# Preparing a selective scan one batch element at a time, with split rests formed in PSUM and scan rows stored repeated in DRAM

## The chip, the cores and the metric

The program runs on one core of one Trainium2 chip. The metric is the device time of one execution in microseconds (us), lower is better. A core has TensorE (PE; its weight loads are PEld), VectorE (DVE), ScalarE (ACT), GpSimd (POOL) and SyncE (SP), whose queue issues nearly all DMAs here. Each engine runs its own program in order and waits on semaphores.

## The reference, cut to what matters

Input is `x` of 2 batch elements x 1024 positions x 128 features. Six sublayers follow one another, each a residual addition on the layer-normed `x`: a mixture of 8 experts with top 2 (gelu), causal attention with 16 heads, the gelu mixture again, a mixture with top 1 (relu), a selective scan, the relu mixture again. The change is in the scan:

```python
xn = rmsnorm(layernorm(x))
delta_lo, Bs, Cs = split(xn @ x_proj_w.T, [8, 72])
delta = softplus(delta_lo @ dt_proj_w.T + dt_proj_b)
# 32 chunks of 64 positions, each from h = 0; per step, for all chunks
h = exp(delta[..., None] * A) * h + delta[..., None] * B[:, None, :] * xn[..., None]
y = einsum('mdn,mn->md', h, C)
x = x + (y + layernorm(x) * D) @ out_proj_w.T
```

## The kernel before, in words

**Stages.** The plan is gelu mixture, attention, gelu mixture, relu mixture, scan, relu mixture. Positions are handled in 16 tiles of 128, or in four blocks `g` of 512: blocks 0 and 1 are batch element 0, blocks 2 and 3 are element 1. A mixture puts its rows in order of expert with indirect DMAs, works through 15 tiles for each batch element, stores the results, gathers them back and adds them to `x`. In the first relu mixture the adds of element 0 and the layer norm of its blocks come on DVE after the last tile of element 1 (`along` in `relu_tasks`); the adds of element 1 follow in `relu_mixture_vector`, and the rest is in the `scan_*` functions.

**Preparation of the scan** (`scan_tensor`, `scan_scalar`, `scan_vector`, `scan_pool`), all four blocks together: rms norm (`xr`), transposes to features x positions (`turn_rows`), low rank projection (`low_rank`), step sizes `dt` (`steps_of`, then softplus through Exp and Ln on ACT), `B` and `C` (`rows_b`), `u = dt * xn`, and the skip term with its output projection. `dt`, `u` and `b` are then each split into a sum of three bf16 parts: a cast, the rest (value minus part), a cast of the rest, and so on. `dt` and `u` are cast on ACT with rests on DVE; `b` is split on POOL.

**Rows in DRAM.** The scan multiplies through TensorE with 12 contraction rows: the products of parts that matter, for 2 batch elements. So the 3 parts are needed in 6 places: the first three, the first two, the first one (`RUNS`). The parts go to DRAM scratch, and SP fetches them in groups of steps: `fetch_inputs(k)` for `u` and `b` of 4 steps, `fetch_dt(k)` for the step sizes of 8 steps. The scratch holds each part once, so each fetch takes one DMA for each run.

**The steps** are 64, in units of 4. For a unit, TensorE spreads step sizes times decay weights over 16 banks (`spread_bank`) and ACT takes their exponentials (`decay_bank`) into one of two buffers `decayf`. At a step DVE (columns 0 to 1023) and POOL (1024 to 2047) multiply the state by the decay, and DVE adds the products of `u` and `b` that TensorE wrote (`inputs`, `add_input`). TensorE's order at step 0 is: spread of bank 16, half of the inputs of step 1, spreads of banks 17 and 18, the other half, then the output of step 0.

**Shared memory.** `uparts` and `bparts` lie in `decayf[1]`, the buffer of the second unit, and `dtparts` lies in the state buffers of steps 1 and 2. So ACT waits for `u_out` and `b_out`, the landing of the last stores of `u` and `b`, before its first exponential of the second unit (bank 16), and the first decay of the state waits for `dt_out`:

```python
            if q == 0 and u == 1:
                e.wait_ge(b_out, 16)
                e.wait_ge(u_out, 16 * 2)
```

TensorE has two banks for the spreads and may go two ahead of ACT, so the spread of bank 18 waits for that exponential, and what follows it in TensorE's order waits too.

Of the kernel before, what the change touches and what calls it, by code (L numbers as in the profile page):

```python
# [83 lines left out]
HANDED = 34  # L84
B2_STEPS = 9
# [3 lines left out]
def build(nc, t_in, scratch, out):  # L89
    with ExitStack() as ctx:  # L90
# [27 lines left out]
        identb = sb("identb", [P, P], BF16)  # L118
        maxima = sb("maxima", [P, ST_, HG, 2])
# [68 lines left out]
        zeros = at(8192, HT * D).rearrange("p (i d) -> p i d", d=D)  # L188
        b2w = at(9216, E * D)[0:NPART].rearrange("p (e d) -> p e d", d=D)
# [56 lines left out]
        zt, xd, soft, lof = [decayf[0][:, n * T:(n + 1) * T] for n in range(4)]  # L246
        xr = zt.rearrange("p (i d) -> p i d", d=D)
        loT = lof[0:RANK].rearrange("p (k t) -> p k t", k=4)
        uparts, bparts = [decayf[1][:, n * NPART * T // 2:(n + 1) * NPART * T // 2].bitcast(BF16).rearrange(
            "p (a n) -> p a n", a=NPART) for n in range(2)]  # L250
        urest = decayf[1][:, NPART * T:NPART * T + T]
        bfull = hsf[0]
# [109 lines left out]
        def relu_tasks(st, nxt):  # L362

            t = lambda w, g: (st, w, g)
            if st is relus[0]:
                before = []
                between = [(gelus[1], "gadd", 1)] + rows_of(st, 1) + [t(w, 1) for w in ROUTED]
                runs = ((0, NTL), (NTL, B * NTL))
                along = {5: [t("rweights", 0)], NTL + 5: [t("rweights", 1)]}
            else:  # L370
# [4 lines left out]
            along[B * NTL + 2] = [t("add", n) for n in range(HT)]  # L375
            if nxt:
                along[B * NTL + 2] += rows_of(nxt, 0)
# [10 lines left out]
            "zeroed", "lo_done", "loT_ready", "dt_done", "bc_done", "bf_ready", "cT_ready", "z_added", "z_ready",  # L388
            "exp_ready", "ln_ready", "dt_ready", "u_ready", "u_turned", "u_cast", "u_rest", "b_step", "b_split", "dt_cast", "dt_rest", "skip_done", "prep_done",
# [106 lines left out]
        def _(sp):  # L496
# [31 lines left out]

            def gelu_put(m, b, stores):
# [6 lines left out]
            clear(1)  # L536
            sp.dma_start(b2w.rearrange("p i d -> p (i d)"), t_in["b2"].partition_broadcast(NPART)).then_inc(bias_in, 16)
# [16 lines left out]
            for v in range(NU):  # L554
# [5 lines left out]
                for to, pad, turned in ((qT[v % 2], qpad, f"q_turned{v % 2}"), (kT[v % 3], kpad, f"k_turned{v % 2}")):  # L560
                    sp.dma_start_transpose(to.rearrange("p i a t -> p (i a) t"),
                                           pad[:, v % 2].rearrange("p i h c -> p (i h c)")).then_inc(AT[turned], 16)
            gelu_fetch(1, 0)
# [34 lines left out]
            if "scan" in stage_of:  # L598
                sp.wait_ge(apart_step, 5)
                sp.dma_start(scratch["ap"].rearrange("a d n -> d a n"), apart[:]).then_inc(stored, 16)  # L600
                sp.wait_ge(stored, 16)
                sp.wait_ge(SC["zeroed"], 2)
                for c0, na in RUNS:
                    for dg in range(DG):
                        for b in range(B):
                            r0 = KR * dg + 2 * c0 + b
                            sp.dma_start(aw[r0:r0 + 2 * na - 1:2, dg::DG, b * STATE:(b + 1) * STATE],
                                         scratch["ap"][NPART - na:NPART, dg::DG, :]).then_inc(aw_in, 16)

                def fetch_inputs(k):  # L610
                    for r in range(RG):
                        m2, hh = r // 2, r % 2
                        for c0, na in RUNS:
                            rows = slice(32 * r + 2 * c0, 32 * r + 2 * c0 + 2 * na)
                            for to, name, a0, landed in ((usf, "u", 0, u_in), (bsf, "b", NPART - na, b_in)):
                                of = scratch[name][m2, TI * k:TI * (k + 1), a0:a0 + na, :, hh, :]
                                sp.dma_start(to[k % 2][rows].rearrange("p (t n) -> p t n", t=TI),
                                             of.rearrange("t a b n -> (a b) t n")).then_inc(landed[k % 2], 16)

                def fetch_dt(k):  # L620
                    for dg in range(DG):
                        ng = len(range(dg, D, DG))
                        for c0, na in RUNS:
                            r0 = KR * dg + 2 * c0
                            sp.dma_start(dts[k % 2][r0:r0 + 2 * na, 0:ng, :],
                                         scratch["dt"][dg::DG, k, 0:2 * na, :].rearrange("g r n -> r g n")
                                         ).then_inc(dt_in[k % 2], 16)

                sp.wait_ge(SC["b_split"], NTB)
                sp.dma_start(scratch["b"].rearrange("m t a b h n -> (m t) a (b h n)"), bparts).then_inc(b_out, 16)  # L630
                sp.wait_ge(SC["dt_cast"], NPART * NTB)
                for c0, na in RUNS:
                    sp.dma_start(scratch["dt0"][:, 2 * c0:2 * c0 + 2 * na, :],
                                 dtparts[:, 0, 0:na].rearrange("p a b n -> p (a b) n")).then_inc(dt0_out, 16)
                sp.wait_ge(SC["u_cast"], NPART * NTB)
                for m2 in range(2):
                    sp.dma_start(scratch["u"][m2, 0:TI].rearrange("t a b h n -> t a (b h n)"),
# [1503 lines left out]
```

## Time and profile before

| | before |
|---|---|
| median of 3 runs | 1268.53 us (1263.01 to 1269.63) |
| the profiled execution | 1267.1 us |
| its span, first to last instruction | 1265.3 us |
| mean granted TensorE clock | 0.839 of full speed |
| busy: PE, DVE, ACT, POOL | 74%, 57%, 47%, 45% |

The shares are means over six stages. The stretch in question runs from the end of the first relu mixture, at about 774 us, to about 905 us. Times below are microseconds from the start of the span.

### The profile page before, as it was taken

What the parts mean: (1) busy time and instruction counts of PE and PEld (TensorE: products, weight loads), DVE (VectorE), ACT (ScalarE), POOL (GpSimd) and SP (SyncE); (2) the same over time, 40 slices, a digit from 0 to 9 for tenths busy, and PEclk for the clock granted to TensorE, in tenths of its full rate; (3) what the DMA queues carried; (4) which work ended last, traced back from release to release, by engine and by line L of the source; (5) the groups of instructions that cost most, each with busy time, mean ns of one, the idle gap of its engine ahead of it and who ended that gap; (6) DMA issues with size and microseconds to landing.
All of it is one profiled execution on the core that took longest, in us unless ns stands there. A gap on an engine that the chain in (4) does not pass through costs nothing. (4 is left out here: it accounts for less than half of the span.)

```text
span 1265.3 us, 27378 instructions
## 1 busy us (share of the span) xinstructions
PE 930.6 (74%) x9784; PEld 610.5 (48%) x9784; DVE 718.5 (57%) x1912; ACT 593.4 (47%) x1262; POOL 572.0 (45%) x571
## 2 busy tenths in 40 slices
PE   2789825588888887779987554637888888884893
PEld 2689702122222223368974433325666666653572
DVE  5341466677788873323222525565788787885332
ACT  1255601266666667255653222465566565631241
POOL 1475153733333311404416272333788787881322
PEclk9999855589999997689988677856889787876897
DMA  6542031012111200033313111033111111011232
GB/s 228 156 130 66 26 74 33 1 34 35 34 34 35 35 1 1 25 123 90 92 39 86 38 54 47 4 129 83 41 40 40 41 39 35 27 35 49 62 86 70
DMA packets 118808, 72.69 MB, mean 57 GB/s; under 512 B 56332, under 2 KB 113428, under 8 KB 117783
## 3 DMA queue, kind: packets, MB, share of 16 engines
q1 hardware_dynamic: 112535, 58.36, 17.4%
q0 software_dynamic: 6144, 12.60, 3.4%
q8 instruction: 82, 1.34, 0.4%
q14 instruction: 47, 0.39, 0.1%
HBM read 37.06 MB, written 25.48 MB: 49 GB/s over the span
## 5 line engine op out<-in xcount | busy, mean ns | idle before, releaser
L1606 POOL TENSOR_TENSOR arena<-arena 128x512 f32<-128x512 f32 x126 | 215.0, 1724 | 88.3 <-ACT arena L1329 37.8
L1329 ACT ACTIVATE arena<-ps 128x512 f32<-128x512 f32 x256 | 143.5, 596 | 109.6 <-PE ps L1024 103.1
L1281 ACT ACTIVATE arena<-ps 128x1024 f32<-128x1024 f32 (+1 forms) x192 | 148.3, 810 | 86.1 <-PE ps L929 82.6
L1989 DVE TENSOR_TENSOR arena<-arena,ps 128x1024 f32<-128x1024 f32 x189 | 154.4, 859 | 18.6 <-PE ps L1037 17.6
L914 PE MATMUL ps<-arena 64*128 64x512 bf16 (+3 forms) x384 | 109.0, 361 | 60.4 <-issue 23.2
L1923 DVE CUSTOM_DVE_ANT_0 arena<-ps,arena 128x512 f32<-128x512 f32 (+3 forms) x256 | 112.1, 488 | 50.5 <-PE ps L914 48.9
L1530 POOL TENSOR_SCALAR_AFFINE_SELECT arena<-arena 128x512 f32<-128x512 f32 x64 | 41.0, 641 | 187.7 <-ACT arena L1281 187.2
L914 PEld LDWEIGHTS ps<-arena 64*128 64x128 bf16 x384 | 28.1, 95 | 182.1 <-DVE maxima L1923 90.8
L799 PE MATMUL ps<-arena 128*128 128x128 f32 x736 | 102.8, 285 | 14.0 <-ACT arena L1211 10.7
L808 PE MATMUL ps<-arena 128*128 x736 | 100.9, 281 | 5.1 <-ACT arena L1225 5.1
L1635 POOL DMA_INDIRECT xs_rows<-xn,gslot_of x64 | 62.2, 971 | 91.1 <-DVE gslot_of L1792 58.5
L799 PEld LDWEIGHTS ps<-arena 128*128 128x128 f32 x736 | 93.4, 199 | 18.8 <-ACT arena L1211 13.9
L1642 POOL DMA_INDIRECT arena<-ys_rows,gslot_of x64 | 61.8, 966 | 74.7 <-DMA ys_rows<-arena 56.1
L808 PEld LDWEIGHTS ps<-arena 128*128 128x128 f32 x736 | 92.1, 196 | 7.1 <-issue 6.8
L944 PE MATMUL ps<-arena 128*32 128x512 f32 (+3 forms) x768 | 89.5, 540 | 7.2 <-POOL arena L1530 7.2
L2001 DVE TENSOR_TENSOR arena<-arena 128x1024 f32<-128x1024 f32 x63 | 77.7, 1234 | 28.9 <-ACT arena L1329 28.9
L1926 DVE TENSOR_REDUCE maxima<-ps 128x1 f32<-128x512 f32 x128 | 81.1, 684 | 22.6 <-PE ps L914 21.3
L1872 DVE COPY arena<-arena 128x512 f32 x68 | 33.3, 491 | 100.0 <-PE ps L799 92.3
L1052 PE MATMUL ps<-arena 128*32 128x128 f32 x2048 | 86.3, 321 | 0.1
L929 PE MATMUL ps<-arena 64*128 64x512 bf16 (+3 forms) x384 | 82.7, 351 | 4.4 <-ACT arena L1281 4.4
L1225 ACT ACTIVATE arena<-ps 128x512 f32<-128x512 f32 x92 | 55.1, 599 | 41.4 <-PE ps L799 41.3
L1666 POOL DMA_INDIRECT arena<-ys_rows,slot_of x32 | 30.4, 951 | 95.8 <-DMA ys_rows<-arena 87.3
(236 smaller groups left out, 1686.3 us busy)
## 6 DMA issues: line engine op xcount, KB each, us to landing
arena<-xs_rows SPq DMA_DIRECT2D x8, 512.0 KB, 5.4
ys_rows<-arena SPq DMA_DIRECT2D x8, 512.0 KB, 3.4
ys_rows<-arena SPq DMA_DIRECT2D x8, 320.0 KB, 2.5
xs_rows<-arena SPq DMA_DIRECT2D x4, 512.0 KB, 7.2
arena<-up_dram SPq DMA_DIRECT2D x4, 512.0 KB, 7.7
arena<-dn_dram SPq DMA_DIRECT2D x4, 512.0 KB, 8.4
arena<-up_dram SPq DMA_DIRECT2D x2, 1024.0 KB, 6.3
arena<-dn_dram SPq DMA_DIRECT2D x2, 1024.0 KB, 8.8
```

What stands on the lines that cost most here:

```text
L799: mm = e.matmul(ps[:, n1 % 2, c * P:(c + 1) * P], gwup[:, n1 % 2, c * P:(c + 1) * P], gxT[:, n1 % 2, :], start=True, stop=True)
L808: mm = e.matmul(ps[:, 4 + n2 % 2, 0:P], ghT[:, n2 % 2, c * P:(c + 1) * P], wdn[:, bass.ds(ex, 1), c, :].rearrange("p e d -> p (e d)"), sta ...
L914: mm = e.matmul(ps[:, n % 2, m * w:(m + 1) * w], qT[vp][rows, i, h // HP, :], kT[v % 3][rows, 4 * half:4 * half + w // P, h // HP, :], sta ...
L929: mm = e.matmul(ps[:, 2 + 2 * pair + h, 0:w], kT[v % 3][rows, j, pair, :], qm[rows, vp, pair, half * 512 + q0:half * 512 + 512], start=Tru ...
L944: mm = e.matmul(ps[32 * h:32 * h + 32, 6 + half, q0:512], vpad[:, vp, j, h, :], probT[:, n % 2, h, 0:w], start=(j == 0), stop=(w == P), sk ...
L1052: mm = e.matmul(ps[32 * ml:32 * ml + 32, 6 + u % 2, 0:D], cz[:, u % 2, ml, (4 * mh + t4) * 32:(4 * mh + t4 + 1) * 32], hsf[t % 3][:, m * D ...
L1281: e.activation(probT[:, m % 2, 2 * pair:2 * pair + 2, 0:w], ps[:, 2 + 2 * pair:4 + 2 * pair, 0:w], ACT.Exp, scale=SCALE).then_inc(AT["exp_ ...
L1329: e.activation(to, ps[:, 4 + n % 2, :].rearrange("p (d m t) -> p t m d", d=DBK, t=TU), ACT.Exp, scale=-1.0).then_inc(SC["decay_ready"], 1)
L1606: e.tensor_tensor(hsf[t % 3][:, cols], decayf[u % 2][:, t4 * W + cols.start:t4 * W + cols.stop], hsf[(t - 1) % 3][:, cols], ALU.mult).then ...
L1923: ins = e.tensor_tensor_reduce(masked_s[n % 2][:, m * w:(m + 1) * w], of, causal[:, 4 * P - w:4 * P], 1.0, MASKED, ALU.add, ALU.max, to)
L1926: ins = e.tensor_reduce(to, of, AX.X, ALU.max)
L1989: e.tensor_tensor(to, to, of, ALU.add).then_inc(SC["added"], 1)
```

## The change

**Split by batch element.** The preparation of blocks 0 and 1 is done ahead of that of blocks 2 and 3 on every engine. The adds of element 0, its layer norm and its rms norm move ahead of the tiles of element 1 (`between`), and its `xr` between the last of those tiles. The adds and norm of element 1 move into `scan_vector`, behind the softplus of element 0. The absolute value in the softplus goes from DVE to ACT (`soft_size`), a Ln table load stands ahead (`log_set`), so that ACT loads a table eight times where it did four times.

**Rests in PSUM.** For `u` and `b`, TensorE adds minus the cast part onto the value in its PSUM bank (`b_rest`, `u_rest`, with `minus_b`, minus the identity). The casts then read PSUM, on ACT, and for `b` of element 1 on DVE. POOL does no split any more.

**First step sizes.** The step sizes of the first 8 steps are split on DVE (`dt_first`), apart from the other 56, and stored and fetched first.

**Rows repeated.** The scratch holds all 12 rows. A fetch of `u` or `b` is 4 DMAs where it was 12, a fetch of `dt` 2 where it was 30, and the decay weights come in 10 where they came in 60 (their rows are placed in DRAM during attention). The stores write each part as often as it is needed, 12 rows where there were 6, with three DMAs for each half of the chunks.

```diff
-                sp.dma_start(scratch["b"].rearrange("m t a b h n -> (m t) a (b h n)"), bparts).then_inc(b_out, 16)
...
-                sp.dma_start(scratch["dt"].rearrange("d k r n -> d (k r n)"),
-                             dtparts.rearrange("p k a b n -> p (k a b n)")).then_inc(dt_out, 16)
...
-                    sp.dma_start(scratch["u"][m2, TI:CHUNK].rearrange("t a b h n -> t a (b h n)"),
-                                 uparts[m2 * CHUNK + TI:(m2 + 1) * CHUNK]).then_inc(u_out, 16)
...
+                def store_rows(name, parts, t0, t1, landed):
+                    for m2 in range(2):
+                        for c0, na in RUNS:
+                            a0 = 0 if name == "u" else NPART - na
+                            sp.dma_start(scratch[name][m2, t0:t1, c0:c0 + na].rearrange("t a b h n -> t a (b h n)"),
+                                         parts[m2 * CHUNK + t0:m2 * CHUNK + t1, a0:a0 + na]).then_inc(landed, 16)
...
+                sp.wait_ge(SC["b_cast"], NPART * NTB)
+                store_rows("b", bparts, 0, TI, stored)
+                sp.wait_ge(SC["dt0_cast"], B)
...
+                fetch_rows(bsf, "b", 0, b_in)
+                sp.wait_ge(dt0_out, 16 * nr)
+                fetch_dt(0)
+                sp.wait_ge(SC["u_cast"], NPART * NTB)
+                store_rows("u", uparts, 0, TI, stored)
+                sp.wait_ge(stored, 16 * (1 + 6 * nr))
+                fetch_rows(usf, "u", 0, u_in)
                 sp.wait_ge(SC["dt_cast"], NPART * NTB)
                 for c0, na in RUNS:
...
+                    sp.dma_start(scratch["dt"][1:, :, 2 * c0:2 * c0 + 2 * na, :].rearrange("k d r n -> d k (r n)"),
+                                 dtparts[:, 1:, 0:na].rearrange("p k a b n -> p k (a b n)")).then_inc(dt_out, 16)
+                store_rows("u", uparts, TI, CHUNK, u_out)
+                store_rows("b", bparts, TI, CHUNK, b_out)
+                sp.wait_ge(u_out, 16 * 2 * nr)
+                sp.wait_ge(b_out, 16 * 2 * nr)
                 fetch_inputs(1)
...
             if q == 0 and u == 1:
-                e.wait_ge(b_out, 16)
-                e.wait_ge(u_out, 16 * 2)
+                e.wait_ge(b_out, 16 * 2 * len(RUNS))
+                e.wait_ge(u_out, 16 * 2 * len(RUNS))
...
+            def u_rest(a, g):
+                e.wait_ge(SC["u_cast"], U_CASTS.index((a, g)) + 1)
+                e.matmul(ps[:, g, :], minus_b[:], uparts[:, a, g * TB:(g + 1) * TB],
+                         start=False, stop=True, skip_group_check=True).then_inc(SC["u_rest"], 1)
```

**SP's queue.** Before, from the store of `b` to the first row fetch; the last stores of `u` (`60x6144 x2`, line 651) stand behind the 24 row fetches of which the last row here is the first:

```order
L630 DMA b_parts<-arena 128x6144 [waits scan_b_split]
L633 DMA dt_parts<-arena 128x768 [waits scan_dt_cast]
L633 DMA dt_parts<-arena 128x512
L633 DMA dt_parts<-arena 128x256
L637 DMA u_parts<-arena 4x6144 [waits scan_u_cast]
L637 DMA u_parts<-arena 4x6144
L641 DMA arena<-dt_parts 120x12x128 [waits dt0_out]
L643 DMA arena<-dt_parts 96x128
L645 DMA dt_parts<-arena 128x6144
L617 DMA arena<-u_parts 6x4x512 [waits stored,b_out]
```

In the change, the last stores, from those of `dt` to the second of `b`; four more of `b` follow, then the fetch that waits for them:

```order
L667 DMA dt_parts<-arena 128x7x768 [waits scan_dt_cast]
L667 DMA dt_parts<-arena 128x7x512
L667 DMA dt_parts<-arena 128x7x256
L647 DMA u_parts<-arena 60x6144
L647 DMA u_parts<-arena 60x4096
L647 DMA u_parts<-arena 60x2048
L647 DMA u_parts<-arena 60x6144
L647 DMA u_parts<-arena 60x4096
L647 DMA u_parts<-arena 60x2048
L647 DMA b_parts<-arena 60x6144
L647 DMA b_parts<-arena 60x4096
```

What stood as one DMA of 128 partitions for `b`, early, is now six of 60 partitions behind six of `u` and three of `dt`.

**ACT's start of the scan.** Before, from the Sqrt table to the first copy of `b`:

```order
L1184 ACT_TABLE_LOAD
L1184 ACTIVATE std<-mv,eps 128x4 [waits ln_var_ready] x4
L1363 ACTIVATE std<-veps 128x16 [waits scan_rms_ready]
L1366 COPY xnT<-ps 128x512 [waits scan_xr_turned] x2
L1370 COPY arena<-ps 8x512 [waits scan_lo_done]
L1366 COPY xnT<-ps 128x512 [waits scan_xr_turned]
L1370 COPY arena<-ps 8x512 [waits scan_lo_done]
L1366 COPY xnT<-ps 128x512 [waits scan_xr_turned]
L1370 COPY arena<-ps 8x512 [waits scan_lo_done] x2
L1379 COPY arena<-ps 128x512 [waits scan_bc_done]
```

In the change, from the Exp of element 0 to the Sqrt of the first block of element 1:

```order
L1473 ACTIVATE arena<-arena 128x512 [waits scan_z_ready] x2
L1481 ACT_TABLE_LOAD
L1481 ACTIVATE arena<-arena 128x512 [waits scan_exp_ready] x2
L1486 CAST arena<-ps 128x512 [waits scan_bc_done] x2
L1496 ACTIVATE arena<-ps,dskip 128x512 [waits scan_xn_turned] x2
L1492 COPY arena<-ps 64x2x256 [waits scan_bc_done] x2
L1486 CAST arena<-ps 128x512 [waits scan_b_rest,scan_bc_done] x2
L1507 CAST arena<-ps 128x512 [waits scan_u_turned] x2
L1486 CAST arena<-ps 128x512 [waits scan_b_rest,scan_bc_done] x2
L1276 ACT_TABLE_LOAD
L1276 ACTIVATE std<-mv,eps 128x4 [waits ln_var_ready]
```

The casts of element 0 have moved ahead of the Sqrt (`std<-mv`) on which the norm of element 1 waits.

**DVE around the adds of element 1.** Before, the last norm of element 0 and the adds:

```order
L1734 RECIPROCAL rstd<-std 128x4 [waits ln_var_ready,ln_std_ready]
L1738 COPY allvar<-mv 128x4 [waits rstd_ready]
L1739 COPY allrstd<-rstd 128x4
L1741 TENSOR_SCALAR xn<-x,mv,rstd 128x128 x4
L1845 SCALAR_TENSOR_TENSOR x<-arena,wtop,x 128x128 [waits rows_moved1] x8
L1717 BN_STATS stats<-x 128x6 [waits rt_added,ln_xn_ready]
```

In the change, from the sums of the softplus of element 0 to the same adds and what follows:

```order
L2181 SCALAR_TENSOR_TENSOR arena<-arena 128x512 [waits scan_z_added,scan_ln_ready] x2
L2187 TENSOR_TENSOR xnT<-arena,xnT 128x512 [waits scan_dt_ready,scan_bc_done] x2
L2161 CAST arena<-arena 128x128 [waits scan_dt_ready]
L2164 TENSOR_TENSOR arena<-arena 128x2x8x8 [waits chain]
L2161 CAST arena<-arena 128x128 [waits chain]
L2164 TENSOR_TENSOR arena<-arena 128x2x8x8 [waits chain]
L2161 CAST arena<-arena 128x128 [waits chain]
L1987 SCALAR_TENSOR_TENSOR x<-arena,wtop,x 128x128 [waits rows_moved1] x8
L1846 BN_STATS stats<-x 128x6 [waits rt_added,ln_xn_ready]
```

The adds (`x<-arena,wtop,x`) have moved behind nine instructions of element 0, of which the first two wait for the logarithms on ACT.

## Rows read from the trace of the kernel before

**Rows 1.** Windows: us, busy us by engine, clock, DMA share, GB/s

```profile
788.00:854.00 66.00, 30.07 (x152) 18.45 (x152) 42.39 (x99) 34.15 (x72) 19.61 (x20) 0.68 0.19 64
```

**Rows 2.** Timeline of DVE: start us, us, line, operation, idle before

```profile
788.10 2.19 DVE L1845 SCALAR_TENSOR_TENSOR x<-arena,wtop,x 128x128 f32<-128x128 f32 x8 [4.70 <-DMA arena<-ys_rows,slot_of]
798.27 4.29 DVE L2015 SCALAR_TENSOR_TENSOR arena<-xn,rstd,nw 128x128 f32<-128x128 f32 x16
863.90 2.42 DVE L1983 COPY arena<-ps 128x1024 f32<-128x1024 f32 x3 [9.01 <-PE ps L1037]
```

**Rows 3.** Timeline of PE, the same columns

```profile
773.48 0.71 PE L871 MATMUL ps<-arena 128*128 x4
799.47 2.17 PE L1066 MATMUL ps<-ident,arena 128*128 128x128 f32 x8 [25.28 <-DVE arena L2015]
869.05 0.61 PE L1024 MATMUL ps<-arena 120*128 120x64 bf16 x8 [2.73 <-ACT arena L1329]
```

**Rows 4.** Timeline of ACT, the same columns

```profile
854.18 9.77 ACT L1329 ACTIVATE arena<-ps 128x512 f32<-128x512 f32 x16
868.40 1.09 ACT L1329 ACTIVATE arena<-ps 128x512 f32<-128x512 f32 x2 [4.45 <-DMA u_parts<-arena]
```

**Rows 5.** Timeline of the SP queue's DMA issues, the same columns

```profile
832.93 0.34 SPq L630 DMA_DIRECT2D b_parts<-arena  x1
845.40 1.16 SPq L641 DMA_DIRECT2D arena<-dt_parts  x1
846.60 1.78 SPq L643 DMA_DIRECT2D arena<-dt_parts  x1
859.87 0.78 SPq L651 DMA_DIRECT2D u_parts<-arena  x2
876.17 9.88 SPq L625 DMA_DIRECT2D xn<-dt_parts  x30
```

**Rows 6.** Waits in the steps of the scan: us in total, times, longest

```profile
PE ps L1024 <- DMA xn<-dt_parts: 4.0, 1, 4.0
ACT arena L1329 <- DMA u_parts<-arena: 4.4, 1, 4.4
```

**Rows 7.** Timeline of DVE, first decay of three units of steps

```profile
883.83 1.23 DVE L2001 TENSOR_TENSOR arena<-arena 128x1024 f32<-128x1024 f32 x1 [2.36 <-ACT arena L1329]
904.77 1.23 DVE L2001 TENSOR_TENSOR arena<-arena 128x1024 f32<-128x1024 f32 x1 [2.33 <-ACT arena L1329]
921.04 1.23 DVE L2001 TENSOR_TENSOR arena<-arena 128x1024 f32<-128x1024 f32 x1 [1.94 <-ACT arena L1329]
```

**Rows 8.** DMA landing: the b store (KB, us), then line L651

```profile
b_parts<-arena SPq DMA_DIRECT2D x1, 1536.0 KB, 5.1
DMA to landing us min/median/max: 5.0/6.6/8.1
```

**Rows 9.** Windows around the b store and the u stores, columns of rows 1

```profile
834.00:836.00 2.00, 1.67 (x7) 1.27 (x8) 2.00 (x7) 0.97 (x3) 0.00 (x0) 0.50 0.94 393
860.00:867.00 7.00, 5.33 (x81) 3.87 (x80) 3.10 (x4) 3.64 (x7) 1.10 (x1) 0.50 0.81 212
```

**Rows 10.** Groups of the preparation: count, busy us, mean ns of one, idle before

```profile
L1066 PE MATMUL ps<-ident,arena 128*128 128x128 f32 x16 | 3.5, 361 | 25.3 <-DVE arena L2015 25.3
L1366 ACT COPY xnT<-ps 128x512 f32<-128x512 f32 x4 | 2.3, 587 | 4.2 <-PE ps L1066 4.2
L1071 PE MATMUL ps<-xnT,xpw 128*8 128x512 f32 x8 | 4.7, 671 | 0.0
L1076 PE MATMUL ps<-arena,dtw 8*128 8x512 f32 x8 | 4.5, 640 | 0.0
L2021 DVE TENSOR_SCALAR arena<-ps,dtb 128x512 f32<-128x512 f32 x4 | 3.0, 751 | 7.4 <-PE ps L1076 7.4
L1375 ACT ACT_TABLE_LOAD x1 | 1.3, 1283 | 0.0
L1375 ACT ACTIVATE arena<-arena 128x512 f32<-128x512 f32 x4 | 2.6, 642 | 0.0
```

More of the change, by code:

```diff
@@ L367, in relu_tasks @@
                 between = [(gelus[1], "gadd", 1)] + rows_of(st, 1) + [t(w, 1) for w in ROUTED]
+                between += [t("add", n) for n in range(HT)] + rows_of(nxt, 0) + [(nxt, "rms", 0)]
                 runs = ((0, NTL), (NTL, B * NTL))
                 along = {5: [t("rweights", 0)], NTL + 5: [t("rweights", 1)]}
+                along.update({NTL + 6 + n: [(nxt, "xr", n)] for n in range(HT)})
             else:
@@ L610, in fetch_inputs @@
[L610 to L618, printed above, removed]
@@ new lines, in turn_norm, with skip @@
+            def turn_norm(g):
+                if g >= 2:
+                    e.wait_ge(SC["cT_ready"], g - 1)
+                e.wait_ge(LN["xn_ready"], stage_of["scan"]["norm"] + g + 1)
+                for j in range(TPB):
+                    mm = e.transpose(ps[:, xd_bank(g), j * P:(j + 1) * P], xn[:, TPB * g + j, :], ident[:])
+                mm.then_inc(SC["xn_turned"], 1)
+            def skip(g):
+                e.wait_ge(SC["xd_ready"], g + 1)
+                if g >= 2:
+                    e.wait_ge(SC["cT_ready"], g + 1)
+                for i in range(TPB * g, TPB * (g + 1)):
+                    mm = e.matmul(ps[:, 6 + g % 2, i % TPB * P:(i % TPB + 1) * P], xd[:, i * P:(i + 1) * P], opw[:],
+                                  start=True, stop=True)
+                mm.then_inc(SC["skip_done"], 1)
@@ L1181, in task_scalar @@
         def task_scalar(e, st, what, g):
-            if what == "stats":
+            if what == "rms":
+                e.wait_ge(SC["rms_ready"], g + 1)
+                half = slice(g * HT, (g + 1) * HT)
+                e.activation(std[:, half], veps[:, half], ACT.Sqrt).then_inc(SC["rms_std"], 1)
+            elif what == "stats":
                 e.wait_ge(LN["var_ready"], st["norm"] + g + 1)
@@ L1359, in scan_scalar @@
         def scan_scalar(e):
[L1360 to L1363 removed]
+            st = stage_of["scan"]
             def rows_copy(g):
@@ new lines, in scan_vector @@
+                z_add(0)
+                z_add(1)
+                dt_sum(0)
+                dt_sum(1)
+                u_product(0)
+                u_product(1)
+                dt_first(0)
+                add_half(relus[0])
+                task_vector(st, "stats", 2)
+                task_vector(st, "norm", 2)
+                task_vector(st, "stats", 3)
+                task_vector(st, "norm", 3)
+                task_vector(st, "rms", 1)
+                for i in range(HT, NT):
+                    task_vector(st, "xr", i)
```

464 lines of the change are left out of this document (281 added, 183 removed).

## The prediction

> **What bounds the kernel now.** I read the windows of the stage first, then the timelines of DVE, PE and ACT through it, then the SP queue, the waits in the steps, and the groups of the preparation for prices.
>
> The preparation fills most of 788 to 854 us, where no engine is busy throughout: DVE, the busiest, for 42.4 of 66 us, at a mean TensorE clock of 0.68 [rows 1]. It is a chain of short instructions with hand-overs. It begins at 788.10, when the gathered rows of element 1 have landed and DVE adds them, although element 0 was complete long before; `xr` starts at 798.27 and the first state is copied at 863.90 [rows 2]. TensorE ended its last tile at 774.2 and sat idle for 25.3 us [rows 3]. So there is room to start earlier.
>
> The first step is not what the steps wait for, though. ACT starts the exponentials of the first unit at 854.18, then stops, and starts those of the second at 868.40, released by the landing of the `u` stores, after 4.45 us of waiting [rows 4]. TensorE's third spread of step 0 starts behind that, at 869.05, after a wait on ACT [rows 3]; half the inputs of step 1 stand behind it in its order. So the moment that sets the rest of the kernel is the landing of the last stores out of `decayf[1]`: call it the **restart**, 868.4. Those stores are issued at 859.87, behind 24 row fetches [rows 5].
>
> A second stall follows: TensorE waits 4.0 us for the second fetch of `dt` [rows 6], which SP issues in 30 DMAs from 876.17 to 886.05 [rows 5]. From the first decay of unit 1 to that of unit 2 is 20.94 us, from there to unit 3 it is 16.27 us, so the stall costs 4.7 us [rows 7].
>
> **The change, part by part.** *Element 0's adds, norm and `xr`* go into stretches where DVE waits for tiles; the eight `xr` cost 0.27 us each (4.29 over 16, rows 2), 2.1 us if none were hidden. They end before 774 and bear on nothing but the chain below. I take 0.
>
> *First chain.* It starts at 774.2. From the groups, a block or table each [rows 10]: transposes 0.87 (3.5 over 4 blocks), copy 0.59, two low-rank products at 1.17, two step products at 1.12, add 0.75, absolute value 0.6 (as the copy), Exp table 1.28, two Exp at 0.64, Ln table 1.28, two Ln at 0.64, sum 0.75. That is 13.3, and with 1.0 for some ten hand-overs 14.3 us: to 788.5. Two products for `u` (0.75 each) and five small instructions for the first step sizes (1.3, an estimate) bring DVE to 791.3. Only then does it add element 1, whose rows landed at 788.1: 3.2 us late.
>
> *Norm of element 1.* From those adds to `xr` it took 10.2 us [rows 2]. In ACT's new order twelve casts and copies of element 0 (7.1 us at 0.59) and a Sqrt table stand between the second Ln (787.5) and the first Sqrt; with about 1 us of waits the Sqrt comes at 797, while its input is there at 795. So 2 us more: 791.3 + 10.2 + 2.0 = 803.5, and eight `xr` end at 805.7.
>
> *Second chain.* TensorE's transposes wait 0.7 us for the skip copies: 806.4 + 14.3 = 820.7. First step sizes 1.3, products 1.5, the last two casts of `b` 1.2: 824.7. The casts of `dt` and `u` follow on ACT until about 830 and are not last. The additions in PSUM that replace DVE's rests are bf16 products of 512 columns; no such row is here, but they lie between nothing and 1.17 us (the f32 one), and a cast precedes and follows each, so all of them together add 0 to 3 us. I take 0. POOL's split of `b` (19.6 us busy in rows 1) was early already; leaving it out saves nothing.
>
> *SP's queue.* From 824.7: six stores of `b` (0.35 each, after the 0.39 of line 651 and the 0.34 of line 630) 2.1, three of the first `dt` 1.2, four row fetches 1.3, the `dt` fetch 2.9 (1.16 + 1.78, rows 5), six stores of `u` 2.1, their landing 2, four fetches 1.3. Sum 12.9: the remaining stores of `dt`, `u` and `b` are issued from 837.6, where before `u` went at 859.9. The decay weights, early in this queue, are out of the way in either case.
>
> *The stores.* What stands last now is 7/8 of `dt`, 12 rows of 256 bytes for 128 partitions and 7 groups, 2.75 MB, then `u` and `b` with 60 steps of two halves, 6 rows of 4096 bytes: 2.95 MB each. Before, 1.47 MB of `u` were what the restart waited for. So the bytes ahead of the restart are 8.65 MB. The price is in two rows: the store of `b`, from all 128 partitions, moved at 393 GB/s; those of `u`, from 60 partitions at a time, moved 1.48 MB in the 7 us from 860 to 867, at 212 GB/s, with the DMA engines busy for 0.81 of it [rows 9]. The landing of the former, 5.1 us, is 4.0 of transfer and 1.1 fixed; the latter landed 5.0 and 8.1 us after issue [rows 8]. The new stores of `u` and `b` have 60 partitions in each DMA, one half after the other, so I take 212 for them: 5.90 MB in 27.8 us (15.0 at 393). For `dt`, 128 partitions but pieces of 512 to 1536 bytes, between 7.0 (393) and 13.0 (212); nearer to the former by its partitions, 8.5.
>
> The rule in the Trainium skill that speaks against this part (SBUF — State Buffer, section "Door 1: The DMA port swizzle") says that partitions 0 to 63 reach 8 of the 16 ports, and that two DMAs on the two halves gained only 6% over one. By half of its 436 GB/s, 5.90 MB would take 27.1 us, an estimate, and the total would be 0.7 us lower; the trace's 212 agrees with it.
>
> So the restart comes at 837.6 + 1.1 + 8.5 + 27.8 = 875.0, which is 6.6 us later than before, although the first step can start about 19 us earlier: the `dt` fetch lands near 834, and a table load and 9.77 us of exponentials [rows 4] end near 845. That gain has nowhere to go.
>
> *Behind the restart.* The second `dt` fetch is 2 DMAs behind 8; at 0.3 us and 2.9 us it is issued within 5.5 us of the restart and lands some 4 us later, well before bank 32 is asked for 15.4 us after it (868.4 to 883.8). The 4.7 us stall goes. Later fetches are waited for nowhere in the rows, so their smaller number is worth 0. Stores of weights and zeros during earlier stages go into a waiting queue: 0, at most 1 us.
>
> **The sum.** 6.6 later, 4.7 saved: +1.9 on the profiled execution's 1267.1 (span 1265.3), 1269.0. The median of the runs is 1.4 above the profiled one, so 1270.4; I say 1270. Bounds: the issue at 834.5 (casts and hand-overs cheaper) to 841; `dt` 7.0 to 13.0; `u` and `b` 15.0 to 27.8; stall saved 0 to 4.7. All low, the restart is at 857.6 and the median near 1253; all high, at 882.9 and, with the stall kept, near 1283.
>
> **The rivals.** *Faster: the stores run at the full rate.* The 212 may come from the row fetches that ran beside the first of the `u` stores, not from the 60 partitions. Then 8.65 MB at 393 take 22.0: restart 860.7, 7.7 earlier, total 12.4 less, 1256. For it: the fetches were in that window, and the share was 0.81, not 0.94. Against: most of them were over before 862, and the two stores together did no better than 212.
>
> *Slower: a cold TensorE stretches both chains.* Step products ran at the full level of the clock, but the mean was 0.68 [rows 1], and in the new order TensorE waits between small pieces. At the lower level (1.2 GHz) the 5.45 us of each chain's TensorE terms could double: up to 10.9 us, stores issued at 848.5, total up to 1281. It decides from about 4.5 us on. For it: two chains instead of one, with idle stretches in the second. Against: the first now follows the tiles without the 25.3 us of idling.
>
> *The early start does nothing because the store is not waited for*: excluded by the wait on `u_out` and `b_out` in the code and its 4.45 us.
>
> **How the numbers follow.** A median within 0.5%, 6.3 us, is about what a measurement of this kernel can't tell from no change. The forecast, stores at half rate and issue near 838, I give 0.55, with 1263 to 1276 as its own range; the faster rival 0.26; the slower 0.17; 0.02 for what I don't see. The forecast's tails about cancel. Faster 0.26, same 0.55, slower 0.19. The range leaves out a tenth at each end: 1253 to 1280.
>
> **What would show it.** Right: the first state copy near 846; then an ACT wait of about 29 us on the stores of `u` or `b`, ending near 875; DMA near 212 GB/s through it; no TensorE wait for `dt` behind it; DVE's adds of element 1 at about 791. Wrong: a restart before 866 (rate or chain), or TensorE at the lower clock through the second chain with stores issued after 842.

## The result and the profile after

| | before | changed |
|---|---|---|
| median, 33 runs each | 1263.34 us (1256.08 to 1273.35) | 1272.24 us (1266.31 to 1283.0) |
| span of the profiled execution | 1265.3 us | 1274.0 us |
| mean granted TensorE clock in it | 0.839 | 0.835 |

The ratio is 1.0072, with a 95% interval of 1.0057 to 1.0087: the change costs 0.72%, or 9 us. The forecast was no clear change (+0.15% of the profiled execution), with 0.19 for slower by over 0.5%. Its 1270 us lies near the median of 1272, but it was reckoned from 1268.5, the median of three runs, where 33 give 1263.3. So that nearness is in part luck: what is to be compared is the difference of the two kernels, +1.9 us said and +8.9 measured.

Windows of the changed kernel, columns as in [rows 1]: the two chains of the preparation, the wait of the spreads, the first unit, and the wait before the restart.

```profile
774.00:788.00 14.00, 11.03 (x51) 5.71 (x51) 3.86 (x7) 10.72 (x18) 7.81 (x8) 1.00 0.29 73
788.00:829.00 41.00, 25.84 (x106) 15.98 (x106) 28.42 (x93) 31.89 (x69) 0.00 (x0) 0.75 0.04 6
829.00:844.00 15.00, 5.07 (x78) 4.30 (x79) 0.00 (x0) 5.74 (x10) 0.00 (x0) 0.61 0.38 90
844.00:851.00 7.00, 5.67 (x95) 4.42 (x92) 2.19 (x3) 4.25 (x8) 0.00 (x0) 0.50 1.02 363
851.00:879.00 28.00, 0.24 (x5) 0.08 (x2) 2.68 (x3) 0.00 (x0) 3.51 (x2) 0.50 0.88 221
```

The new order works: the first chain follows the tiles with the clock at full, and by 829 all preparation is done. But from 851 to 879 all engines together are busy for 6.5 us, while the DMA engines move 221 GB/s. That is the wait the prediction spoke of. The rows that answer to [rows 2, 3, 4, 7]: timelines of DVE, then of PE and of ACT.

```profile
785.93 1.29 DVE L2181 SCALAR_TENSOR_TENSOR arena<-arena 128x512 f32<-128x512 f32 x2 [5.15 <-ACT arena L1481]
789.66 2.18 DVE L1987 SCALAR_TENSOR_TENSOR x<-arena,wtop,x 128x128 f32<-128x128 f32 x8
802.21 2.19 DVE L1884 SCALAR_TENSOR_TENSOR arena<-xn,rstd,nw 128x128 f32<-128x128 f32 x8
817.39 1.29 DVE L2181 SCALAR_TENSOR_TENSOR arena<-arena 128x512 f32<-128x512 f32 x2 [0.38 <-ACT arena L1481]
821.24 1.28 DVE L2170 CAST arena<-ps 128x512 bf16<-128x512 f32 x2
848.81 2.42 DVE L2129 COPY arena<-ps 128x1024 f32<-128x1024 f32 x3 [20.90 <-PE ps L1073]
893.02 1.23 DVE L2147 TENSOR_TENSOR arena<-arena 128x1024 f32<-128x1024 f32 x1 [2.35 <-ACT arena L1421]
909.13 1.22 DVE L2147 TENSOR_TENSOR arena<-arena 128x1024 f32<-128x1024 f32 x1 [1.70 <-ACT arena L1421]
927.87 1.22 DVE L2147 TENSOR_TENSOR arena<-arena 128x1024 f32<-128x1024 f32 x1 [1.30 <-ACT arena L1421]
```

```profile
774.92 1.04 PE L1104 MATMUL ps<-ident,arena 128*128 128x128 f32 x8
836.74 1.01 PE L1060 MATMUL ps<-arena 120*128 120x64 bf16 x16 [9.56 <-DMA arena<-dt_parts]
879.94 0.61 PE L1060 MATMUL ps<-arena 120*128 120x64 bf16 x8 [28.70 <-ACT arena L1421]
```

```profile
838.70 1.08 ACT L1421 ACTIVATE arena<-ps 128x512 f32<-128x512 f32 x2
879.29 1.08 ACT L1421 ACTIVATE arena<-ps 128x512 f32<-128x512 f32 x2 [30.43 <-DMA b_parts<-arena]
```

The first state is copied 15.1 us earlier than before (848.81 against 863.90), and the restart comes 10.9 us later (879.29 against 868.40), behind 30.4 us of waiting for the landing of `b`. Behind it 6.5 us are won: unit 1's first decay comes 13.7 us after the restart (before 15.4), unit 2's 16.1 us later (before 20.9, the `dt` stall). At unit 3 2.5 us are lost again (18.7 against 16.3), and the end of the span is 8.7 us later than before.

The SP queue of the changed kernel, answering to [rows 5]; columns: start, us to issue, line, transfer, count.

```profile
822.55 5.25 SPq L647 DMA_DIRECT2D b_parts<-arena  x6
827.85 2.23 SPq L655 DMA_DIRECT2D dt_parts<-arena  x3
831.18 1.56 SPq L629 DMA_DIRECT2D arena<-b_parts  x4
832.78 0.37 SPq L638 DMA_DIRECT2D arena<-dt_parts  x1
833.19 0.68 SPq L640 DMA_DIRECT2D arena<-dt_parts  x1
833.91 5.28 SPq L647 DMA_DIRECT2D u_parts<-arena  x6
842.00 1.55 SPq L629 DMA_DIRECT2D arena<-u_parts  x4
843.60 2.40 SPq L667 DMA_DIRECT2D dt_parts<-arena  x3
846.04 13.29 SPq L647 DMA_DIRECT2D u_parts<-arena  x6
859.37 12.80 SPq L647 DMA_DIRECT2D b_parts<-arena  x6
```

SP is busy issuing from 843.60 to 872.2 almost without a gap, 2.2 us a store, where a store of the same 60 partitions took 0.39 before [rows 5]. So there are three candidates for what holds the restart: the 60 partitions of each store, the bytes, and SP's own issue time.

### The profile page after: what moved, and what is told of

The parts are those of the page before. It is cut to its first block and busy times, and to the rows that moved or that the text cites. A ratio compares the mean times of both kernels' runs of the same rounds, so it can differ in the third digit from the quotient of the medians.

```text
span 1274.0 us, 26970 instructions
## 1 busy us (share of the span) xinstructions
PE 939.3 (74%) x9800; PEld 614.6 (48%) x9800; DVE 709.2 (56%) x1923; ACT 601.8 (47%) x1278; POOL 553.3 (43%) x551
## 5 line engine op out<-in xcount | busy, mean ns | idle before, releaser
L1421 ACT ACTIVATE arena<-ps 128x512 f32<-128x512 f32 x256 | 143.2, 597 | 135.9 <-PE ps L1060 103.8
L818 PEld LDWEIGHTS ps<-arena 128*128 128x128 f32 x736 | 91.7, 196 | 20.6 <-ACT arena L1303 16.5
L1060 PE MATMUL ps<-arena 120*128 120x64 bf16 (+1 forms) x1024 | 54.2, 205 | 52.3 <-ACT arena L1421 40.1
L1060 PEld LDWEIGHTS ps<-arena 120*128 120x128 bf16 (+1 forms) x1024 | 42.2, 105 | 68.3 <-ACT arena L1421 49.8
```

Of the source, the lines that this page charges most:

```text
L818: mm = e.matmul(ps[:, n1 % 2, c * P:(c + 1) * P], gwup[:, n1 % 2, c * P:(c + 1) * P], gxT[:, n1 % 2, :], start=True, stop=True)
L1060: mm = e.matmul(ps[:, 4 + n % 2, j * 64:(j + 1) * 64], aw[0:nk, d, :], of[:, :, th * TU:(th + 1) * TU], start=True, stop=True)
L1421: e.activation(to, ps[:, 4 + n % 2, :].rearrange("p (d m t) -> p t m d", d=DBK, t=TU), ACT.Exp, scale=-1.0).then_inc(SC["decay_ready"], 1)
```

## The experiments

The theory (A): the stores of the repeated `u` and `b`, which reach only half of the partitions at a time, move at about half of the rate of a store from 128, and set the restart; the earlier preparation by itself is a gain. Single executions differ in what lies ahead of the scan: the same first stores of `b` leave at 817.87 us in one profile below and at 835.20 in another. So restarts are compared as distances from the first issue of `dt`'s rest, 35.7 us in the changed kernel (843.60 to 879.29), and totals as ratios to the kernel before on the same chip, with their 95% intervals.

**The two halves of the change apart.** First, the new preparation with the DRAM rows of before:

```diff
-                store_rows("u", uparts, TI, CHUNK, u_out)
-                store_rows("b", bparts, TI, CHUNK, b_out)
+                for m2 in range(2):
+                    sp.dma_start(scratch["u"][m2, TI:CHUNK].rearrange("t a b h n -> t a (b h n)"),
+                                 uparts[m2 * CHUNK + TI:(m2 + 1) * CHUNK]).then_inc(u_out, 16)
```

> The changed preparation (split by batch element, rests in PSUM, first step sizes split on their own), with the DRAM rows of before: u, b and dt stored once, b over 128 partitions in one DMA, the rest of u in two DMAs of 60 partitions, fetches in the many small pieces of before. Theory A (the repeated rows hold the restart, by the time their stores of 60 partitions take): the last stores are issued at about 843 to 844 us, dt is 1.5 MB and the rest of u 1.5 MB instead of 2.8 and 5.9 MB, restart at about 856 us instead of 879.3 (before 868.4), and the dt fetch in pieces costs its 4.8 us again at the third unit; total 11 to 13 us under before, ratio about 0.990. Rival B (the new preparation itself is what is late): restart not under 866 us, ratio 1.000 or more.

Measured: ratio 0.9852 (0.9825 to 0.9878), 18.7 us under before. Timelines of SP, then of ACT and DVE:

```profile
841.18 0.34 SPq L670 DMA_DIRECT2D dt_parts<-arena  x1
841.56 1.32 SPq L673 DMA_DIRECT2D u_parts<-arena  x2
860.77 10.20 SPq L644 DMA_DIRECT2D xn<-dt_parts  x30
```

```profile
853.13 1.08 ACT L1424 ACTIVATE arena<-ps 128x512 f32<-128x512 f32 x2 [4.56 <-DMA u_parts<-arena]
```

```profile
866.87 1.23 DVE L2150 TENSOR_TENSOR arena<-arena 128x1024 f32<-128x1024 f32 x1 [2.36 <-ACT arena L1424]
892.18 1.23 DVE L2150 TENSOR_TENSOR arena<-arena 128x1024 f32<-128x1024 f32 x1 [1.30 <-ACT arena L1424]
```

The restart is at 853.1, 15.3 us earlier than before; the wait for the stores is 4.6 us. The `dt` fetch, in 30 pieces behind 24 row fetches, now costs more: TensorE waits 5.9 us for it, and from unit 1 to unit 2 it is 25.3 us, 9.2 more than in the changed kernel. Rival B falls. The opposite half, the repeated rows on the old preparation (the fetch of the decay weights stays there as it was; the new one was in the half above):

```diff
-                sp.dma_start(scratch["b"].rearrange("m t a b h n -> (m t) a (b h n)"), bparts).then_inc(b_out, 16)
+                store_rows("b", bparts, 0, TI, stored)
...
+                store_rows("u", uparts, TI, CHUNK, u_out)
+                store_rows("b", bparts, TI, CHUNK, b_out)
```

> The kernel before with only the DRAM rows of the change: u, b and dt repeated, stored in pieces of 60 partitions in the changed kernel's order, fetched whole. Theory A: the rows cost on the old preparation what they cost on the new one: 33 to 37 us from the first issue of dt's rest to the restart, which falls at 885 to 892 us instead of 868.4, and 5 to 7 us less behind it: 10 to 18 us slower than before, ratio 1.008 to 1.015. Rival B (the new preparation is what makes the changed kernel slower): ratio 1.003 or less.

Measured: ratio 1.0208 (1.0188 to 1.0229), more than expected. The issue of `dt`'s rest, and the restart:

```profile
850.40 3.42 SPq L646 DMA_DIRECT2D dt_parts<-arena  x3
```

```profile
890.36 1.08 ACT L1329 ACTIVATE arena<-ps 128x512 f32<-128x512 f32 x2 [24.83 <-DMA b_parts<-arena]
```

40.0 us lie between them, above the 33 to 37 expected, with the eight first fetches in the middle of the queue; the restart, 22 us later than before, is in the range given. The product of the two halves, 0.9852 times 1.0208, is 1.0057; both together gave 1.0072, which is the same within the intervals. So the halves add up: the preparation gains about 1.5%, the rows lose about 2.1%.

**Partitions, bytes or the number of DMAs.** In three kernels the first four rows go to DRAM tensors of their own, so that the rest can be stored as whole rows; its place in SP's program stays. Six DMAs of 128 partitions:

```diff
-                            sp.dma_start(scratch[name][m2, t0:t1, c0:c0 + na].rearrange("t a b h n -> t a (b h n)"),
-                                         parts[m2 * CHUNK + t0:m2 * CHUNK + t1, a0:a0 + na]).then_inc(landed, 16)
+                        sp.dma_start(scratch[name][:, :, c0:c0 + na].rearrange("m t a b h n -> (m t) a (b h n)"),
+                                     parts[:, a0:a0 + na]).then_inc(landed, 16)
```

> As the changed kernel, rows repeated and in the same place of SP's program, but the rest of u and b leaves in three DMAs of 128 partitions each instead of six of 60 (the first four rows go to DRAM tensors of their own, so 6.3 MB instead of 5.9 MB leave here). Theory A (60 partitions move at about half the rate of 128): 393 GB/s instead of about 212, restart at 867 to 870 us instead of 879.3, total about 11 us under the changed kernel, ratio to before 0.996 to 1.000. Rival C (the bytes written to DRAM set the time, whatever the partitions): restart at 879 to 881 us, ratio 1.007 to 1.009.

Twelve DMAs of 128 partitions (each cut by batch element), and twelve of 64 (each cut by half):

```diff
+                            sp.dma_start(scratch[name][:, :, c0:c0 + na, b].rearrange("m t a h n -> (m t) a (h n)"),
+                                         parts[:, a0:a0 + na, b * S:(b + 1) * S]).then_inc(landed, 16)
```

> As the changed kernel, but the rest of u and b leaves in twelve DMAs of 128 partitions (whole rows, each cut by batch element, 6.3 MB; the first four rows in DRAM tensors of their own): as many DMAs as in the changed kernel, all partitions in each. From the first issue of dt's rest to the restart the changed kernel took 35.7 us, and the kernel with six DMAs of 128 partitions 24.7 us. Theory A (half the partitions, half the rate): 23 to 27 us, ratio to before 0.993 to 0.999. Rival E (the number of DMAs, each of which SP issues in about 2.2 us): 34 to 38 us, ratio 1.005 or more.

```diff
+                            sp.dma_start(scratch[name][m2, :, c0:c0 + na].rearrange("t a b h n -> t a (b h n)"),
+                                         parts[m2 * CHUNK:(m2 + 1) * CHUNK, a0:a0 + na]).then_inc(landed, 16)
```

> The same 6.3 MB and the same number of DMAs, twelve, each of 64 partitions, the lower 64 first and then the upper 64 of each tensor. Theory A: 6.3 MB at 212 to 230 GB/s and dt ahead of it, 35 to 39 us from the first issue of dt's rest to the restart, ratio to before 1.006 to 1.011. Rival F (60 partitions are badly divided over the DMA engines, 64 are not): 23 to 27 us, ratio 0.993 to 0.999.

| rest of `u` and `b` | DMAs, partitions | from `dt`'s rest to restart | ratio to before |
|---|---|---|---|
| changed kernel, 5.9 MB | 12 of 60 | 35.7 us | 1.0072 (1.0057 to 1.0087) |
| 6.3 MB | 6 of 128 | 24.7 us | 0.9956 (0.9935 to 0.9978) |
| 6.3 MB | 12 of 128 | 25.4 us | 1.0016 (0.9984 to 1.0048) |
| 6.3 MB | 12 of 64 | 36.6 us | 1.0102 (1.0066 to 1.0138) |

A window inside these stores, in the same order (six of 128, twelve of 128, twelve of 64); the last two columns are DMA share and GB/s:

```profile
857.00:873.00 16.00, 2.39 (x43) 1.61 (x40) 4.86 (x5) 0.78 (x2) 3.51 (x2) 0.50 1.04 419
```

```profile
855.00:871.00 16.00, 2.18 (x40) 1.46 (x34) 4.87 (x5) 0.56 (x2) 3.51 (x2) 0.50 1.06 399
```

```profile
853.00:873.00 20.00, 0.00 (x0) 0.00 (x0) 0.96 (x1) 0.00 (x0) 1.98 (x2) 0.50 0.98 232
```

The same bytes in the same number of DMAs move at 399 or at 232 GB/s, by whether all partitions or half of them are in each. So theory A holds; rivals C (bytes), E (number of DMAs) and F (60 against 64) fall. Whether it is the number of partitions that counts, or that they all lie in one half, no run separates. The restart with six DMAs came at 876.6 us and not at 867 to 870, as `dt`'s rest left only at 851.95 in that execution. The rule of the Trainium skill (SBUF — State Buffer, "Door 1: The DMA port swizzle"), by which 64 partitions in one half reach 8 of 16 ports and some 218 GB/s, comes near the measured 232, which is 6% above it. Another of its rules (DMA: Bandwidth & Descriptors, "Why a DMA increments its semaphore by 16 and not by 1") gives 60 partitions 15 DMA engines and 64 partitions 16, an estimated 6%. The trace agrees that this is not the factor of two: 221 GB/s with 60 partitions and 232 with 64 are 5% apart. The total with twelve DMAs of 128 is a little above what was expected (up to 0.999); the restarts agree within 1 us, so that part of it lies elsewhere, and is open.

**SP's issue time.** The six stores of the rest of `b` leave SP for POOL's queue, and in a second kernel the stores of the upper partitions of both:

```diff
+                e.wait_ge(stored, 16 * (1 + 6 * len(RUNS)))
+                e.wait_ge(SC["dt_cast"], NPART * NTB)
+                store_rows("b", bparts, 0, b_out)
+                store_rows("b", bparts, 1, b_out)
```

> As the changed kernel, but the six stores of the rest of b are issued by POOL beside SP's six of u; both start with the lower 64 partitions and go on to the upper. Theory A (the rate of the half of the partitions binds, SP's long issue times are only the wait for room behind it): nothing gained, restart at 876 to 882 us, ratio to before 1.004 to 1.009. Rival D (SP's issue of 2.2 us for each store binds): 13 us of issue leave SP, restart at 866 to 869 us, ratio 0.996 to 1.000.

```diff
+                store_rows("u", uparts, 1, pool_u_out)
+                store_rows("b", bparts, 1, pool_b_out)
```

> As the changed kernel, but POOL issues the stores of the upper 64 partitions (three of u, three of b) beside SP's of the lower 64. Theory A: two halves of the partitions move at once, 212 GB/s becomes 350 to 400, restart at 866 to 870 us, ratio to before 0.996 to 1.000. Rival C (bytes): restart 877 to 881 us, ratio 1.006 to 1.009. Rival D (SP's issue time): the same restart as with all of b on POOL.

Measured: 1.0095 (1.0065 to 1.0125) and 1.0074 (1.0047 to 1.0102). SP's issues of `dt`'s rest and of `u` with `b` on POOL, and the first of these with the upper halves on POOL:

```profile
838.21 17.29 SPq L667 DMA_DIRECT2D dt_parts<-arena  x3
855.54 12.06 SPq L647 DMA_DIRECT2D u_parts<-arena  x6
```

```profile
844.99 20.28 SPq L669 DMA_DIRECT2D dt_parts<-arena  x3
865.31 6.80 SPq L649 DMA_DIRECT2D u_parts<-arena  x3
```

From `dt`'s rest to the restart it is 35.0 and 39.7 us. The first gained nothing, although SP had only half of the large stores: `dt`'s three issues took 17.3 us instead of 2.4, so that SP was busy issuing for 29.4 us, as in the changed kernel (28.6). By itself this leaves open whether SP's time or the data's rate binds; the kernels of the table decide. Twelve stores of the same bytes took SP 17.2 us to issue with 128 partitions in each (10.17 and 7.03, for `u` and `b`) and 28.9 us with 64 (14.64 and 14.26). So the issue time follows the rate of the data, and rival D, a fixed 2.2 us for each store, falls. The second was to show two halves moving at once, and theory A expected 0.996 to 1.000 of it: it missed. POOL's stores began together with `dt`'s and held them up, so SP issued the lower half only from 865.3, when the upper had nearly left. Whether two halves side by side reach the full rate was thus not tried.

**The `dt` fetch by itself**, again in 30 pieces from the second on:

```diff
+                            for c0, na in RUNS:
+                                r0 = KR * dg + 2 * c0
+                                sp.dma_start(dts[k % 2][r0:r0 + 2 * na, 0:ng, :],
+                                             scratch["dt"][k, dg::DG, 2 * c0:2 * c0 + 2 * na, :].rearrange("g r n -> r g n")
+                                             ).then_inc(dt_in[k % 2], 16)
```

> As the changed kernel, but every fetch of step sizes after the first is again made of 30 DMAs. Theory: at 0.34 us an issue it takes 10 us of SP instead of 1.0, of which about half is hidden behind the first unit after the restart; the third unit's first decay comes 4 to 6 us later after the restart (29.8 us in the changed kernel, 39.1 us with the split fetch issued 7.7 us behind the restart), total 4 to 6 us more than the changed kernel, ratio to before 1.009 to 1.014. Rival G (hidden entirely): ratio 1.005 to 1.009.

Measured: 1.0115 (1.0078 to 1.0153), 0.43% or some 5 us over the changed kernel, though the two intervals overlap. SP's fetch, then unit 1's and unit 2's first decays:

```profile
894.90 10.17 SPq L643 DMA_DIRECT2D xn<-dt_parts  x30
```

```profile
907.02 1.23 DVE L2156 TENSOR_TENSOR arena<-arena 128x1024 f32<-128x1024 f32 x1 [2.36 <-ACT arena L1430]
923.00 1.22 DVE L2156 TENSOR_TENSOR arena<-arena 128x1024 f32<-128x1024 f32 x1 [1.57 <-ACT arena L1430]
```

The total is as expected, its place is not: unit 2's decay comes 31.4 us after the restart (891.58), only 1.6 more than in the changed kernel, and TensorE does not wait for `dt` at all. The fetch is out 13.5 us after the restart; before, behind 24 row fetches, it was 17.7 (868.40 to 886.05, [rows 4, 5]) and TensorE waited 4.0. So, in this profile, the fewer row fetches ahead already lift the stall, as rival G had it. Where the other 3 or 4 us of the total go is open.

**Better versions.** Whole stores of repeated rows, as soon as each is cast:

```diff
+                sp.wait_ge(SC["b_cast"], NPART * NTB)
+                store_whole("b", bparts, b_out)
+                sp.wait_ge(SC["u_cast"], NPART * NTB)
+                store_whole("u", uparts, u_out)
```

> The changed kernel with the stores in another order and shape: the first step sizes and their fetch first, then b and then u whole, three DMAs of 128 partitions each, as soon as each is cast, dt's rest last, and then the fetches of b and u. Theory A: b and u (6.3 MB at about 400 GB/s) land by about 842 us, dt by 848, restart at 843 to 850 us instead of 879.3, with no stall for the step sizes behind it; the unit after it 13.7 and the next 16.1 us on; total about 28 us under before, ratio 0.974 to 0.984. Rival B (something else in the new preparation holds the first steps): restart no earlier than the 853 us that the rows of before gave, ratio 0.985 or more.

Measured: 0.9874 (0.9827 to 0.9921), less than theory A said. SP's timeline, and the first state copy:

```profile
830.51 1.32 SPq L652 DMA_DIRECT2D dt_parts<-arena  x3
840.53 12.45 SPq L662 DMA_DIRECT2D dt_parts<-arena  x3
853.02 4.72 SPq L629 DMA_DIRECT2D arena<-b_parts  x4
```

```profile
864.22 2.42 DVE L2124 COPY arena<-ps 128x1024 f32<-128x1024 f32 x3 [26.01 <-PE ps L1068]
```

Behind 6.3 MB the issue of `dt`'s three stores took 12.45 us, and the first fetches of rows stood behind it: a new wait took the place of the old one. The first copy came 33.7 us after the first step sizes were stored (changed kernel: 21.0). So `u` and `b` are stored once (3.1 MB) and only `dt`'s rows repeated:

```diff
+                sp.dma_start(scratch["b"].rearrange("m t a b h n -> (m t) a (b h n)"), bparts).then_inc(b_out, 16)
+                sp.wait_ge(SC["u_cast"], NPART * NTB)
+                sp.dma_start(scratch["u"].rearrange("m t a b h n -> (m t) a (b h n)"), uparts).then_inc(u_out, 16)
```

> The changed preparation; u and b stored once, whole, each in one DMA of 128 partitions and as soon as it is cast (1.57 MB each); only dt's rows repeated, so that each fetch of step sizes stays two DMAs; SP's order: first step sizes, their fetch, b, u, dt's rest, fetch of b, fetch of u. Theory A (what must have landed before the second unit, and the half-rate of 60 partitions): about 5.5 MB instead of 8.3 leave, at about 400 GB/s; the restart falls away as a wait, first state copy 21 to 25 us behind the store of the first step sizes, unit after unit 14 to 16.5 us on, no stall for step sizes; total about 30 us under before, ratio 0.970 to 0.982. Rival B (the kernel with the rows of before, ratio 0.985, has all that the preparation can give): 0.983 to 0.988.

The other two move one block, `dt`'s rest: behind both first fetches, or between them:

```diff
                 fetch_rows(bsf, "b", 0, b_in)
+                sp.wait_ge(SC["dt_cast"], NPART * NTB)
+                for c0, na in RUNS:
...
                 sp.wait_ge(u_out, 16)
                 fetch_rows(usf, "u", 0, u_in)
```

> As the kernel beside it, but dt's rest is stored behind the first fetches of b and u. Theory A: the first state copy comes 0 to 4 us earlier after the first step sizes' store, but the second step waits for dt's rest to land, so the time is within 3 us of the other order: ratio 0.970 to 0.984.

> Rows of u and b stored once and dt's rows repeated, as in the two kernels before; dt's rest is stored between the first fetch of b and the first fetch of u, so that neither the fetch of u stands behind b's fetch and 7 us of SP's issue, nor the second step waits for dt's rest. Theory A: b's fetch is issued at about 831 us, dt's rest at 835, u's fetch at 837; first state copy at 843 to 846 us instead of 848.5, no wait behind it: 2 to 5 us under the kernel with dt first, ratio to before 0.979 to 0.985. Rival: the first copy is no earlier because u's fetch stands behind dt's 2.4 MB in the queue: ratio 0.985 to 0.989.

Measured, in that order: 0.9855 (0.9828 to 0.9881), 0.9894 (0.9856 to 0.9931), 0.9824 (0.9792 to 0.9855). The first two miss what theory A said of them; the first lies where its rival B had it. Of the first, `dt`'s rest on SP and the wait before the first copy, by TensorE's row; of the last, `dt`'s rest and its first copy:

```profile
829.42 7.19 SPq L659 DMA_DIRECT2D dt_parts<-arena  x3
```

```profile
847.85 0.64 PE L1065 MATMUL ps<-arena 12*128 12x128 bf16 x16 [7.98 <-DMA arena<-u_parts]
```

```profile
819.26 1.32 SPq L649 DMA_DIRECT2D dt_parts<-arena  x3
834.01 2.40 SPq L661 DMA_DIRECT2D dt_parts<-arena  x3
```

```profile
846.21 2.42 DVE L2121 COPY arena<-ps 128x1024 f32<-128x1024 f32 x3 [19.26 <-PE ps L1065]
```

The restart is no wait on the landing of `u` and `b` any more; what is left with `dt`'s rest first is the fetch of the first rows of `u`. With `dt`'s rest last, the first copy comes 20.8 us behind the first step sizes' store, 6.4 us earlier than with `dt` first; but the first decay of the state then waits for `dt`'s rest to land: it releases POOL's part at 850.80, and DVE stands idle for 5.9 us before its own (844.85 to 850.75). The last version beats both kernels, by 1.8% and by 2.5% (0.9824 over 1.0072). But the gain over the rows of before (0.9852) that the saved stall promised, some 9 us, is not shown: the intervals overlap, though in the profiles unit 2's first decay comes 9.0 us earlier behind the first step sizes' store (59.0 against 68.0 us). And the middle order did not do what it was to do: its first copy is 26.9 us behind that store, with `dt` first 27.2, as the rival had it. Its ratio is in theory A's range all the same, and not in the rival's; what held its first copy the trace does not name.

## Why the prediction was right or wrong

**Preparation earlier: right, and quicker.** First chain: the softplus sum of element 0 ended at 787.2 (788.5 said); adds of element 1 at 789.66 (791.3); `xr` ended at 804.4 (805.7); last casts of `b` at 822.5 (824.7). TensorE ran the first chain at full clock (1.00 from 774 to 788). The second ran at a mean of 0.86 (804.3 to 818.7), and from the end of `xr` to the end of its softplus sum, at 818.7, it took 14.3 us where 15.0 were said. So the slower rival's doubled terms did not come.

**SP's queue: this step failed.** It was to take 12.9 us from the casts of `b` to the issue of the remaining stores; it took 21.05 (822.55 to 843.60). Mis-sized were the small stores of four partitions: 5.25 and 5.28 us for six, where 2.1 each was reckoned from 0.34 and 0.39 a store [rows 5]. Those prices come from one store alone and from two in a row. In the changed kernel too the first two of the six stores of `b` took 0.25 and 0.29 us; the four behind them took 0.60 to 1.55 each, and there the reckoning failed. With the stores of the first `dt` (2.23 for 1.2), the landings (1.1 not reckoned, 2.8 for 2) and the fetches (0.5 more) the queue was 8.1 us longer, after the `dt` fetch gave back 1.8 (1.1 for 2.9). The stores left at 843.6 and not 837.6. The text had "stores issued after 842" as a sign of a cold TensorE; they were, but SP's queue was the cause.

**The stores: right.** 37.4 us were forecast from the issue to the restart, 35.7 measured; 221 GB/s where 212 was taken, and for `dt` near the full rate, as chosen (363 from 844 to 851). That half of the partitions is the cause was argued from two rows [rows 9]; the stores of 64 and of 128 show it. The faster rival (393 GB/s) falls.

**The restart** was 4.3 us later than said: 2.1 less for the chains, 8.1 more for SP, 1.7 less for the stores.

**Behind it.** The 4.7 us stall went: 4.8 fewer between units 1 and 2. The forecast had two DMAs behind eight row fetches lift it. That it takes the two DMAs is not borne out: with 30 behind eight row fetches TensorE did not wait either. Unit 1 was 1.7 us quicker, which was not foreseen. The 2.5 us lost at the next come with the granted clock: from unit 2's first decay to unit 3's it is 0.68 (909 to 928), before it was 0.92 (904.8 to 921). In the profile with 30 DMAs, with the same preparation and rows, that distance is 16.5 us, so the loss does not come in every execution. Windows of equal length around this stretch, of before and of after:

```profile
902.00:937.00 35.00, 29.59 (x706) 22.91 (x698) 28.82 (x34) 20.86 (x49) 27.60 (x17) 0.91 0.15 38
```

```profile
909.00:944.00 35.00, 30.02 (x641) 23.35 (x638) 28.42 (x32) 19.58 (x47) 27.27 (x16) 0.79 0.17 38
```

The clock is 0.91 and 0.79, with TensorE about as busy. Over windows of 30 us later in the scan the clock goes between 0.77 and 0.94 in the two kernels; that the change moved these dips in every run is not shown. With the 1.9 us lost behind unit 3 it is 4.3 us of this one execution.

**The sum** said +1.9 us and the medians say +8.9: "within 0.5%" was the likeliest case, and slower by 0.72% came. The direction of the restart, its wait and its cause were as forecast; the price of SP's small stores was not. With the measured 8.1 us in its place the sum would have been +10, and slower the likelier side. That +10 is so near to +8.9 is partly luck: in this execution the chains, the stores and unit 1 gave back 5.5 us that were not forecast, and 4.3 us were lost with the clock.

## What to carry to other kernels

Before a layout in DRAM is widened to save fetches, price its stores in the queue where they stand: how many partitions each reaches, and what must land before which wait. A gain ahead of a wait on a transfer is worth nothing until the transfer moves too; here the earlier preparation was worth 1.5% and the rows took 2.1%. Large stores in a queue delay the issue of the small fetches behind them, so what is needed first is to be issued first, and the wait behind it is to be priced too: with `dt`'s rest last, the first copy came 6.4 us earlier and the first decay waited instead.

## What the runs showed of the hardware

The time SP needs to issue a store depends on what was issued ahead of it. The same three stores of `dt`'s rest took 2.40 us to issue in the changed kernel, 7.19 behind 3.1 MB, 12.45 behind 6.3 MB and 20.28 beside POOL's stores. Six stores of four partitions took 5.25 us with little ahead of them, where two such stores before took 0.60: the first two of the six took 0.59 together and the other four 4.62. What those four wait for is open. The busy share of the DMA engines does not tell the two rates of the stores apart: it is 0.98 at 232 GB/s and 1.04 at 419.
